# An attention stage on one core: projections cut into contraction halves, score passes one after the other in turn, two buffers for full queries and keys

**Trace summary.** The page is one execution under the profiler, slowest core; times in us unless marked ns, Lnnn a source line. Parts: engine busy times, 40 slices in busy tenths (PEclk is TensorE's granted clock), DMA queues, the critical chain, the costliest instruction groups (busy, mean ns, idle before and its releaser), DMA issues. The chain is left out here.

```text
span 4183.0 us, 80084 instructions
## 1 busy us (share of the span) xinstructions
PE 3742.0 (89%) x27516; PEld 2902.7 (69%) x27516; DVE 2700.8 (65%) x5625; ACT 1772.3 (42%) x3205; POOL 1377.5 (33%) x1049
## 2 busy tenths in 40 slices
PE   6997788887997999999948998999998969999999
PEld 4886677776887888888824544555555538888888
DVE  5665677775666566666656666666666645666665
ACT  3444344443554333333325555555555553333333
POOL 2665222222665222222332333333323322222222
PEclk9999999998999899999969999999999989999999
DMA  3000000000001000000023323323323310000000
GB/s 102 0 0 14 2 0 0 0 0 1 0 0 38 1 0 0 0 0 0 1 72 88 88 68 87 87 68 88 86 68 91 83 46 6 15 10 10 15 10 16
DMA packets 92753, 131.72 MB, mean 31 GB/s; under 512 B 9824, under 2 KB 42992, under 8 KB 92672
## 3 DMA queue, kind: packets, MB, share of 16 engines
q1 hardware_dynamic: 90624, 130.13, 11.6%
q10 hardware_dynamic: 2048, 0.53, 0.1%
HBM read 71.38 MB, written 58.72 MB: 31 GB/s over the span
## 5 line engine op out<-in xcount | busy, mean ns | idle before, releaser
L1496 DVE TENSOR_REDUCE neg_max_sb<-s_ps 128x1 f32<-128x512 f32 x1024 | 667.3, 685 | 425.6 <-PE s_ps L1220 423.4
L1386 ACT ACTIVATE prob_sb<-s_ps 128x512 f32<-128x512 f32 x1024 | 575.0, 598 | 438.2 <-PE s_ps L1232 428.7
L850 POOL TENSOR_TENSOR m_act_lo_sb<-m_act_sb,m_act_hi_sb 128x512 fp32r<-128x512 f32 x320 | 414.2, 1295 | 1042.6 <-ACT m_act_hi_sb L816 1042.6
L806 ACT ACTIVATE m_silu_sb<-moe_h_ps 128x512 f32<-128x512 f32 x320 | 191.4, 598 | 967.4 <-PE moe_h_ps L761 967.4
L1138 POOL TENSOR_TENSOR prob_sb<-prob_sb,band_sb 128x520 f32<-128x520 f32 (+1 forms) x256 | 285.3, 1115 | 810.2 <-ACT prob_sb L1386 810.0
L904 DVE TENSOR_TENSOR m_act_sb<-moe_h_ps,m_silu_sb 128x512 f32<-128x512 f32 x320 | 220.6, 689 | 502.3 <-ACT m_silu_sb L806 472.7
L1232 PE MATMUL s_ps<-q_stack_sb,k_stack_sb 128*128 128x512 f32 x1024 | 409.1, 459 | 51.0 <-ACT prob_sb L1386 50.0
L529 POOL TENSOR_TENSOR f_sq_lo_sb<-f_sq_sb,f_sq_hi_sb 128x512 fp32r<-128x512 f32 x256 | 329.5, 1295 | 348.6 <-ACT f_sq_hi_sb L504 348.6
L1220 PE MATMUL s_ps<-k_stack_sb,q_stack_sb 96*128 96x512 f32 x1024 | 369.9, 430 | 71.7 <-DMA k_stack_sb<-qk_scratch 52.0
L916 DVE SCALAR_TENSOR_TENSOR x_resident_sb<-moe_y_ps,gates_sb,x_resident_sb 128x256 f32 (+1 forms) x1024 | 422.7, 475 | 0.5
L1232 PEld LDWEIGHTS s_ps<-q_stack_sb,k_stack_sb 128*128 128x128 f32 x1024 | 171.2, 191 | 359.5 <-ACT prob_sb L1386 212.3
(11 more groups left out here) (285 smaller groups left out, 8891.3 us busy)
## 6 DMA issues: line engine op xcount, KB each, us to landing
qk_scratch<-qk_hi_sb SPq DMA_DIRECT2D x128, 256.0 KB
q_stack_sb<-qk_scratch SPq DMA_DIRECT2D x128, 192.0 KB, 4.0
k_stack_sb<-qk_scratch SPq DMA_DIRECT2D x128, 192.0 KB, 4.2
qk_scratch<-qk_lo_sb SPq DMA_DIRECT2D x64, 256.0 KB
x_resident_sb<-x SPq DMA_DIRECT2D x4, 2048.0 KB, 17.7
out<-x_resident_sb SPq DMA_DIRECT2D x16, 512.0 KB
moe_w_values_sb<-routed_w SPq DMA_DIRECT2D x12, 512.0 KB, 6.5
q_stack_sb<-neg_max_t_sb ACTq DMA_DIRECT2D x128, 4.0 KB
```

Source lines behind the costliest of these rows:

```text
L850: nc.gpsimd.tensor_tensor(al[:, slot(e), :], act_f[:, e % 2, :], as_f32(ah[:, slot(e), :]), ALU.subtract).then_inc(low_ready, 1)
L1386: nc.scalar.activation(prob[:, kt % 2, i, :], s2p[i % 2][:, :], ACT.Exp).then_inc(exp_done, 1)
L1496: nc.vector.tensor_reduce(nm[:, g % 2, 2 * (i % 2) + i // 2, qt:qt + 1], s1p[n % 2][:, :], AXIS_X, ALU.max, negate=True).then_inc(max_done, 1)
```

**Starting point.**

- median of 3 runs: 4187.68 us (4182.49 to 4190.27)
- profiled execution, own time: 4184.78 us
- its span: 4183.0 us
- TensorE (PE) busy over the span: 3742.0 us, 89%
- VectorE (DVE) busy: 2700.8 us, 65%
- ScalarE (ACT) busy: 1772.3 us, 42%
- GpSimd (POOL) busy: 1377.5 us, 33%
- mean granted TensorE clock: 0.968 of full speed

**Computes.**

```python
def _L1_attn_ref(x, ocr_context, Wq, bq, Wk, bk, Wv, bv, Wo, bo, ocr_bias):
    D_MODEL, N_HEADS, HEAD_DIM, BAND_RADIUS, BAND_VAL = 256, 16, 16, 2, 0.1
    q = x @ Wq.T + bq + ocr_bias
    k = x @ Wk.T + bk
    v = x @ Wv.T + bv
    ...                       # each to (B, heads, S, 16)
    scores = jnp.einsum('bhsd,bhtd->bhst', q, k) / math.sqrt(HEAD_DIM)
    scores = scores + _band_mask(S, scores.dtype)      # 0.1 where |i - j| <= 2
    attn = jax.nn.softmax(scores, axis=-1)
    out = jnp.einsum('bhst,bhtd->bhsd', attn, v)
    return out @ Wo.T + bo

# in reference():  x = x + _L1_attn_ref(_layernorm(x, axis=-1), ...)
```

**Patch.** Each projection of values and of the output is issued as eight pieces, one contraction half each, where it was four pieces of both halves. All projection pieces get new places, one after a unit; those of the second half of queries and keys move from steps 8 and 9 to steps 5 and 6. The order s2, s2, s1, s1 for two units becomes s2, s1, s2, s1. `full` gets one buffer for each half of the heads (KT of them), which changes what q_full and k_full wait for; to make room, bvs and bvl share the space of oh and ol. The copies, splits and the normalisation of the output move to slots that go with this.

```diff
-QK_AT = [[(3, 2), (4, 0), (4, 1), (4, 2)], [(8, 0), (8, 1), (8, 2), (9, 0)]]
-OT_AT = [(6, 1), (6, 2)]
-Y_AT = [(10, 0), (10, 1), (10, 2), (11, 0)]
-V_AT = [(13, 2), (14, 1), (15, 0), (15, 2)]
+QK_AT = [[(3, 1), (3, 2), (4, 0), (4, 1)], [(5, 0), (5, 2), (6, 1), (6, 2)]]
+OT_AT = [(7, 0), (7, 1)]
+Y_AT = [(8, 1), (8, 2), (9, 0), (9, 2), (10, 1), (10, 2), (11, 0), (11, 1)]
+V_AT = [(12, 1), (12, 2), (13, 0), (13, 2), (14, 1), (14, 2), (15, 0), (15, 1)]
...
-        bvs = core.sbuf("bv_spread", [P, KT, P], F32R, ctx)
-        bvl = core.sbuf("bv_spread_lo", [P, KT, P], F32R, ctx)
...
-        full = core.sbuf("qk_full", [P, 2, TOKENS], F32, ctx)
+        full = core.sbuf("qk_full", [P, KT, 2, TOKENS], F32, ctx)
...
+        bvs, bvl = oh[:, :, 0:P], ol[:, :, 0:P]
...
-                        if more and st in (4, 9):
-                            low_part(b + 1, st // 8)
+                        if more and st in (4, 6):
+                            low_part(b + 1, int(st == 6))
...
-                def tokens(t, xh, xl, n, done):
-
-                    for k in range(KT):
-                        for i, (x, w) in enumerate([(xh, wh), (xh, wl), (xl, wh)]):
-                            op = nc.tensor.matmul(tpy[:, t, :], x[:, k, t * P:(t + 1) * P], w[n][:, k, :],
-                                                  start=(k == 0 and i == 0), stop=(k == KT - 1 and i == 2))
-                    if t == TILES - 1:
+                def tokens(piece, xh, xl, n, done):
+
+                    t, k = piece // KT, piece % KT
+                    for i, (x, w) in enumerate([(xh, wh), (xh, wl), (xl, wh)]):
+                        op = nc.tensor.matmul(tpy[:, t, :], x[:, k, t * P:(t + 1) * P], w[n][:, k, :],
+                                              start=(k == 0 and i == 0), stop=(k == KT - 1 and i == 2))
+                    if piece == TILES * KT - 1:
                         op.then_inc(done, 1)
...
                         for i in range(GH):
-                            if i % 2 == 0:
-                                s2_unit(b, st, i)
-                                s2_unit(b, st, i + 1)
-                            for n in ((i, i + 1) if i % 2 == 0 else ()):
-                                if ahead < STEPS:
-                                    s1_unit(b, ahead, n)
-                                elif more:
-                                    s1_unit(b + 1, ahead - STEPS, n)
+                            s2_unit(b, st, i)
+                            if ahead < STEPS:
+                                s1_unit(b, ahead, i)
+                            elif more:
+                                s1_unit(b + 1, ahead - STEPS, i)
...
                                 if more:
-                                    o_transpose(b - 1, OT_AT.index(at), full_ready, 2 * (KT * b + KT + 1))
+                                    o_transpose(b - 1, OT_AT.index(at), full_ready, 2 * (KT * b + 2 * KT))
...
 # ScalarE
-                    if not first(b) or m == 1:
-                        act.wait_ge(qkl_ready, KT * b + m)
-                    nc.scalar.activation(full[:, 1, :], tp[:, 1, :], ACT.Identity, bias=bk[:, m:m + 1]).then_inc(full_ready, 1)
+                    if not first(b):
+                        act.wait_ge(qkl_ready, KT * b + m - 1)
+                    nc.scalar.activation(full[:, m, 1, :], tp[:, 1, :], ACT.Identity, bias=bk[:, m:m + 1]).then_inc(full_ready, 1)
...
-                            if more and (st, i) in ((4, 3), (9, 1)):
-                                k_full(b + 1, st // 8)
+                            if more and (st, i) in ((4, 2), (6, 3)):
+                                k_full(b + 1, int(st == 6))
...
-                            if more and (st, i) in ((5, 1), (5, 2), (9, 2), (9, 3)):
-                                high_part(b + 1, st // 8, int((st, i) in ((5, 2), (9, 3))))
-                            if before and (st, i) in ((6, 3), (7, 0)):
-                                o_high(b - 1, st - 6)
+                            if more and (st, i) in ((4, 3), (5, 0), (7, 0), (7, 1)):
+                                high_part(b + 1, int(st == 7), int((st, i) in ((5, 0), (7, 1))))
+                            if before and (st, i) in ((7, 2), (7, 3)):
+                                o_high(b - 1, i - 2)
...
 # VectorE
-                            if st % TILES == 2 and i == 3:
-                                if st > 2:
+                            if st % TILES == 3 and i == 2:
+                                if st > 3:
                                     normalise_out(b, st // TILES - 1)
...
-                            if more and (st, i) in ((4, 3), (9, 1)):
-                                q_full(b + 1, st // 8)
-                            if before and st == 7 and i in (0, 1):
-                                o_low(b - 1, i)
+                            if more and (st, i) in ((4, 2), (6, 3)):
+                                q_full(b + 1, int(st == 6))
+                            if before and (st, i) in ((7, 3), (8, 0)):
+                                o_low(b - 1, st - 7)
```

More of the change, by code:

```diff
@@ L1003, in att_stage @@
         oh, ol = (core.sbuf(n, [P, KT, TOKENS], F32R, ctx) for n in ("oh", "ol"))
-        ys = full[:, :, :].rearrange("p k (u d) -> p (k u) d", u=2)
+        bvs, bvl = oh[:, :, 0:P], ol[:, :, 0:P]
+        ys = full[:, 0, :, :].rearrange("p k (u d) -> p (k u) d", u=2)
         s1p = [core.psum(f"s1_{i}", [P, TOKENS], ctx) for i in range(2)]
@@ L1144, in low_part @@
                         pool.wait_ge(written[m], PER_WRITE * b)
-                    nc.gpsimd.tensor_tensor(qkl[:, m, :, :], full[:, :, :], as_f32(qkh[:, m, :, :]),
+                    nc.gpsimd.tensor_tensor(qkl[:, m, :, :], full[:, m, :, :], as_f32(qkh[:, m, :, :]),
                                             ALU.subtract).then_inc(qkl_ready, 1)
@@ L1177, in _, with qk_proj @@
                 pe.wait_ge(crow_ready, 1)
-                def qk_proj(b, m, parts=range(4), after_o=False):
+                def qk_proj(b, m, parts=range(4)):
                     if parts[0] == 0 and m == 0:
@@ L1184, in qk_proj @@
                         pe.wait_ge(full_ready, 2 * (KT * b + m))
-                        if after_o:
-                            pe.wait_ge(ol_ready, b - 1)
                     for part in parts:
@@ L1194, in qk_proj, with v_proj @@
                         op.then_inc(qk_ps, 1)
-                def tokens(t, xh, xl, n, done):
-                    for k in range(KT):
-                        for i, (x, w) in enumerate([(xh, wh), (xh, wl), (xl, wh)]):
-                            op = nc.tensor.matmul(tpy[:, t, :], x[:, k, t * P:(t + 1) * P], w[n][:, k, :],
-                                                  start=(k == 0 and i == 0), stop=(k == KT - 1 and i == 2))
-                    if t == TILES - 1:
+                def tokens(piece, xh, xl, n, done):
[4 more added lines that the diff above has]
+                    if piece == TILES * KT - 1:
                         op.then_inc(done, 1)
-                def v_proj(b, t, after_y):
-                    if t == 0 and after_y:
+                def v_proj(b, piece, after_y):
+                    if piece == 0 and after_y:
                         pe.wait_ge(y_ready, b)
-                    elif t == 0:
+                    elif piece == 0:
                         pe.wait_ge(full_ready, 2 * (KT * b + KT))
-                    tokens(t, core.xh, core.xl, "v", v_ps)
+                    tokens(piece, core.xh, core.xl, "v", v_ps)
                 def s1_unit(b, st, n):
@@ L1277, in o_transpose, with o_project @@
                         op.then_inc(o_ps, 1)
-                def o_project(b, t):
-                    if t == 0:
+                def o_project(b, piece):
+                    if piece == 0:
                         pe.wait_ge(ol_ready, b + 1)
-                    tokens(t, oh, ol, "o", y_ps)
+                    tokens(piece, oh, ol, "o", y_ps)
                 norm.transpose(pe, 0)
@@ L1286, in _ @@
                 qk_proj(0, 1)
-                for t in range(TILES):
-                    v_proj(0, t, False)
+                for piece in range(TILES * KT):
+                    v_proj(0, piece, False)
                 for st in range(AHEAD):
@@ L1330, in body @@
                                 n = QK_AT[1].index(at)
-                                qk_proj(b + 1, 1, range(n, n + 1), before)
+                                qk_proj(b + 1, 1, range(n, n + 1))
                             if before and at in OT_AT:
                                 if more:
-                                    o_transpose(b - 1, OT_AT.index(at), full_ready, 2 * (KT * b + KT + 1))
+                                    o_transpose(b - 1, OT_AT.index(at), full_ready, 2 * (KT * b + 2 * KT))
                                 else:
@@ L1347, in _ @@
                     o_transpose(last, k, *((y_ready, last + 1) if last else (v_ready, 1)))
-                for t in range(TILES):
```

(17 more changed lines are left out.)

**Effect.** Faster: a run takes 2.7% less time than it did.

The kernel after the change takes 4071.15 us (median of 4 runs, 4070.5 to 4072.66) against 4186.51 us before (4 runs): ratio 0.9725, 95% interval 0.9708 to 0.9742, or 115 us less. Its profiled execution has a span of 4070.9 us. TensorE does the same 27516 matmuls in both.

What follows compares the result with a forecast made beforehand. No engine fills attention; TensorE, the busiest, loses time to handshakes. Per sequence 4.5 us from waits plus 2 us key stall less 0.7 us gives 5.8 us, 87 us over 15 sequences: 4100 us, range 4050 to 4170 us.

Steps and rivals of the forecast that it cites:

- That steps lose time to handshakes which pieces could cover: Attention steps with little or no projection work: 9 us per sequence lost to waits, half of it, 4.5 us, expected back.
- That alternation keeps a pass from standing behind another one: Attention score passes: s1 no longer stands behind a second s2; no size of its own, within the 4.5 us.
- That the key stall falls by about 2 us: Wait for reloaded keys, 2.63 us: should nearly go, about 2 us, as their copies start two units earlier.
- That new tight places cost 0.7 us: Four extra ScalarE copies at step 7, and output projection within one unit of its low part: 0.7 us charged.
- The way to the other side: Alternation on two banks stalls TensorE 2 to 3 us per sequence at steps 6 to 8; about 4220 us; slower 0.10.

**Why the prediction was right, and where its sizes were off.**

The forecast was 87 us less, in a range of 17 to 137 us; 115 us were measured. The main cause is that TensorE, with the same matmuls, waits less in the attention stage: a sequence takes 70.5 us instead of 78.1. Of these 7.6 us, 3.0 are in the waits that the profile lists (6.4 to 3.4 us per sequence) and about 0.5 in the clock; the rest lies, by subtraction, in gaps between matmuls too short to be listed. 5.5 of the 7.6 us were won in steps 9 and 10, where the reloaded keys are first read and where three whole output pieces stood in a bunch. No single part of the change is the cause. By single runs, alternating the score passes alone took 38 us off and starting the first half of the queries and keys earlier alone 33 us; the two together took 85 us (ratio 0.9797), and spreading the value and output projections over the steps brought the other 30 us (with them packed at their old places again, the kernel took 4101.8 us, not 4071.2).

- **That steps lose time to handshakes which pieces could cover, 4.5 us per sequence:** right in kind, the term was too small, and this is the largest miss in the sum, 15 us. On top of the earlier keys the order brought 52 us and the spread 30 us, over 15 sequences 5.5 us. How the time came back was only half foreseen. Steps that carry no pieces before or after hardly changed: step 0 went from 4.09 to 3.97 us, step 2 from 3.93 to 3.94. The gain is that a step with pieces costs no more than one without: step 15 takes 3.78 us with two pieces inside. In the timeline of step 0 after, which has no piece, VectorE and ScalarE work almost without a gap; that they set its length, and that pieces of 0.35 us are done while they work, is read from there and was not tested by a run.
- **That alternation keeps a pass from standing behind another one:** shown. With the order alone TensorE's wait for exponentials went from 25.0 to 2.9 us in 640 us; with it undone in the kernel after, 17.9 us are back and 45 us of time.
- **That the key stall falls by about 2 us:** right, by 2.0 us with only the earlier first half (2.53 to 0.53 us) and by 2.2 us in the whole change. What the term left out is the clock. Behind seven of the eight stalls seen before, TensorE ran for about 3 us at 0.50 of its clock; against the eighth this cost about 0.5 us per sequence, an estimated 7 us over 15 sequences.
- **That new tight places cost 0.7 us:** two waits appear, 1.4 us ahead of the first output piece and 0.9 us ahead of the first query piece, and the four extra copies of ScalarE at step 7 do not show (the step went from 4.41 to 3.95 us). The first wait is largely hidden: it lies inside the 17.3 us in which the keys go out and come back. With the output pieces later it was gone, and the wait for keys rose from 0.36 to 1.2 us in its place. Key stall and tight places together were forecast at 1.3 us net; the earlier first half alone, with its own new waits, gave 2.2 us per sequence, the other 13 us of the miss.
- **The way to the other side,** alternation that ties TensorE to the exponentials while the key stall stays: its first half did not come, with the order alone steps 6 to 8 took 0.2 us more and not 2 to 3. Its second half is seen in that kernel, where the key stall grew from 2.5 to 3.0 us and step 9 from 7.86 to 8.65 us. Even so it was 38 us faster.

The two parts give 14 us more together than apart. The first explanation that offers itself, that a faster order only brings TensorE to the keys sooner, is a small part of it: the order adds 0.8 us to step 9 when it is alone and still 0.55 us when the copies start sooner too. The rest stands in steps 5, 6 and 10, where the two together save 0.2, 0.6 and 0.65 us per sequence more than the sum of the single ones. There each part alone brings a wait that the other takes out. The earlier start alone raised TensorE's wait for exponentials from 0.48 to 1.00 us in step 5 and from 0.41 to 1.04 us in step 10, and the order alone brought one of 0.57 us in step 6 for the probabilities from GpSimd. With both, 0.75 us are left in step 5 and nothing in steps 6 and 10.

The distance from the first key copy to the pass that reads the reloaded keys, 17.3 us, did not change with anything that was tried on the engines (17.0 to 17.7 us in all kernels that wait for them). The earlier copies start two units sooner in the sequence, so 4 steps instead of 3.5 lie beside the transfers.

The second half of queries and keys at steps 5 and 6, the two buffers and the places that go with them gave nothing as a group: the kernel with order and early keys only is at 0.9797, the one that has them as well, with packed projections, at 0.9798. By the code they clear the shared PSUM banks at steps 8 and 9, where half of the output pieces now go; that this is needed for the last 30 us was not tried. Whole pieces, one per step, kept 18 of those 30 us, so most of the spread's gain is in the even load of the steps, not in the size of a piece.

**What to carry to other kernels.**

Count what a step without extra work costs: if the engines beside the main one set it, small pieces of extra work, one after each unit, may fit in for nothing, while the same pieces in a bunch make a long step and leave their waits elsewhere. Find the longest chain that runs beside the main engine, here a round trip through DRAM of 17.3 us, and measure it from its start to the instruction that waits for its end: as long as it ends last, a part of what is won beside it comes back as a longer wait, and what helps is to start it sooner. A stall ahead of matmuls can have a second price in the granted clock behind it. Size it over several steps and from several sequences, as the step behind can give a part back and not every stall has it. Two changes that each move waits are not a sum: try them together.

**What the runs showed of the hardware.**

Stretches at 1.2 GHz came with stalls of TensorE, but the length of the stall alone did not decide it. In the attention stage before, from 2200 us on, 12 of 15 waits for keys had one, the shortest of them 2.33 us long; the three without it were 2.61, 2.67 and 2.75 us long. In the kernel with packed projections, a wait of 1.32 us had one (timeline, then the view of busy time and clock):

```profile
3018.61 0.50 PE L1219 MATMUL s_ps<-k_stack_sb,q_stack_sb 96*128 96x512 f32 x1 [1.32 <-DMA k_stack_sb<-qk_scratch]
3021.00:3022.00 1.00, 1.00 (x5) 0.20 (x8) 0.84 (x2) 0.45 (x1) 0.00 (x0) 0.50 0.54 201
```

In the kernel with only the earlier first half, one fell behind a wait of 1.37 us for the normalised input. In the kernel after, waits of 1.42 us left the clock at 2.4 GHz throughout the window. The time of the fall varies too. Behind the stall of 3.12 us in the kernel with the order alone the clock fell about 1.0 us after the matmuls had begun again at 2604.51:

```profile
2604.00:2605.00 1.00, 0.48 (x2) 0.45 (x3) 0.00 (x0) 0.00 (x0) 0.00 (x0) 1.00 1.10 162
2605.00:2606.00 1.00, 1.00 (x6) 0.75 (x5) 0.69 (x1) 0.00 (x0) 0.00 (x0) 0.77 1.05 172
2606.00:2607.00 1.00, 1.00 (x4) 0.67 (x3) 0.34 (x1) 0.77 (x2) 0.00 (x0) 0.50 0.78 203
```

In the kernel before it fell once inside the wait, ahead of the matmul at 3160.03:

```profile
3159.00:3160.00 1.00, 0.00 (x0) 0.00 (x0) 0.00 (x0) 0.00 (x0) 0.00 (x0) 0.89 1.11 211
```

While the key copies went to DRAM the DMA engines were about half busy. The DMA line of the kernel before, 2753 to 2770 us in 40 slices, busy tenths:

```profile
DMA  0004535464554555455555553000038999999999
```

After a start of 1.3 us the copies to DRAM keep the DMA engines at 3 to 6 tenths until 2763.6, then four slices of 0.43 us show next to nothing, then comes the reload at 8 and 9. Looked at in stretches of 0.2 us, data last moves before 2764.0 us, the reload is issued at 2764.43, and its data first move after 2765.2: a gap of about 1.3 us, of which some 0.5 us lie ahead of the issue. The Trainium skill ("DMA: Bandwidth & Descriptors", section "Anatomy of one DMA — SWDGE (gpsimd) path") puts a fixed cost of about 2 us on a transfer, most of it the receipt from the target. That section is about transfers issued by GpSimd; for these, issued by SyncE, the measured gap is shorter, and the part of it that can be the receipt of the last copy is the smaller one.
